# Another order of landing reports and slot releases on the sync engine of a two-layer graph kernel

**Trace summary.** The page is one execution under the profiler, slowest core; times in us unless marked ns, Lnnn a source line. Parts: engine busy times, 40 slices in busy tenths (PEclk is TensorE's granted clock), DMA queues, the critical chain, the costliest instruction groups (busy, mean ns, idle before and its releaser), DMA issues.

```text
span 3605.1 us, 53458 instructions
## 1 busy us (share of the span) xinstructions
PE 2367.4 (66%) x10115; PEld 1747.9 (48%) x10116; DVE 1777.2 (49%) x2976; ACT 697.9 (19%) x2177; POOL 1656.3 (46%) x1820
## 2 busy tenths in 40 slices
PE   2777776877765776788866565666666676565551
PEld 1555554555444654455545454455545454444441
DVE  5665656765655652466654343544435444222225
ACT  3000000000002650233343221432224222000002
POOL 4555555555554555200044444444444444444442
PEclk6788988988886888899988888988889888888886
DMA  3233333333322222233322222222222222222222
GB/s 98 80 108 108 110 104 107 111 107 105 108 89 71 77 79 80 74 96 95 95 63 63 62 64 64 64 64 61 64 63 64 63 64 64 64 63 62 63 63 87
DMA packets 124978, 287.93 MB, mean 80 GB/s; under 512 B 30910, under 2 KB 58550, under 8 KB 124940
## 3 DMA queue, kind: packets, MB, share of 16 engines
q0 software_dynamic: 80016, 219.06, 20.6%
q1 hardware_dynamic: 30884, 42.82, 3.8%
q10 hardware_dynamic: 14040, 25.61, 2.0%
HBM read 254.51 MB, written 32.85 MB: 80 GB/s over the span
## 4 chain that ended last, share of the span: by engine, by line
POOL 20%; DMA 18%; issue 16%; PE 5%; DVE 5%; SPq 4%; ACT 1%; POOLq 0%; DVEq 0%; ACTq 0%
POOL rows L518 20%; DMA rows<-gdram,ids 16%; SPq L373 3%; DMA rows<-in_x_dram,ids 2%; PE ps L1512 2%; PE ps L1484 1%; PE ps L1483 1%; DVE rows L934 1%; DVE rows L936 1%; DVE rows L935 1%; PE ps L1504 1%; DVE st L938 1%; ACT rows L1248 1%; PE ps L1366 0%; DVE rows L974 0%
## 5 line engine op out<-in xcount | busy, mean ns | idle before, releaser
L1366 PE MATMUL ps<-rows,onehot 128*128 x5632 | 1666.5, 456 | 903.4 <-SPq L364 749.7
L1366 PEld LDWEIGHTS ps<-rows,onehot 128*128 128x128 f32 x5632 | 1237.9, 227 | 1283.5 <-issue 1043.4
L518 POOL DMA_INDIRECT rows<-gdram,ids x832 | 788.3, 948 | 762.8 <-SPq L375 539.5
L518 POOL DMA_INDIRECT rows<-in_x_dram,ids x832 | 790.1, 950 | 527.1 <-SPq L375 288.0
L747 DVE TENSOR_TENSOR sums<-sums,ps 128x256 f32 (+1 forms) x552 | 234.0, 424 | 1477.3 <-PE ps L1366 1465.0
L698 DVE SCALAR_TENSOR_TENSOR onehot<-tkey,node_p,ps 128x512 f32<-128x512 f32 (+1 forms) x556 | 493.9, 888 | 39.6 <-issue 35.9
L1215 ACT ACTIVATE rows<-rows,a 128x128 f16<-128x128 f16 x624 | 190.7, 388 | 875.8 <-DVE rows L691 875.8
L691 DVE TENSOR_TENSOR sums<-ps,sums 128x800 f16<-128x800 f32 (+1 forms) x157 | 217.4, 1412 | 5.1 <-issue 5.1
L1180 ACT COPY sums<-ps 128x256 f32<-128x256 f32 x49 | 18.2, 372 | 930.9 <-PE ps L1415 918.4
L1215 ACT ACTIVATE rows<-rows,b 128x128 f16<-128x128 f16 x624 | 189.4, 386 | 0.0
L529 POOL TENSOR_TENSOR rs<-ve,neg_half 128x1 f32 x49 | 26.5, 541 | 325.7 <-DVE ve L941 325.7
(11 more groups left out here) (264 smaller groups left out, 1768.4 us busy)
## 6 DMA issues: line engine op xcount, KB each, us to landing
xpd<-sums ACTq DMA_DIRECT2D x48, 384.0 KB, 2.8
rows<-xpd SPq DMA_DIRECT2D x48, 384.0 KB, 3.1
rows<-in_x_dram,ids POOLq DMA_INDIRECT x832, 2.8
rows<-gdram,ids POOLq DMA_INDIRECT x832, 2.7
xt<-in_x_dram ACTq DMA_DIRECT2D x48, 128.0 KB, 2.1
xt<-in_x_dram SPq DMA_DIRECT2D x48, 128.0 KB, 2.0
gdram<-sums SPq DMA_DIRECT2D x48, 128.0 KB
out_dram<-sums SPq DMA_DIRECT2D x6, 896.0 KB
```

Source lines behind the costliest of these rows:

```text
L518: pool.indirect_dma_start(rows[:, at:at + D], None, source, bass.IndirectOffsetOnAxis(ap=ids[:, p, s * h + k:s * h + k + 1], axis=0)).then ...
L1366: prod = M.matmul(ps[:, h, 0:width], onehot[:, u, k, :], rows[:, bass.ds(at + k * stride, width)], start=(k == 0), stop=(k == q - 1))
```

**Old kernel.**

- median of 3 runs: 3609.03 us (3607.24 to 3610.11)
- the profiled execution's own time: 3606.85 us
- its span, first to last instruction: 3605.1 us
- TensorE busy (products): 2367.4 us, 66% of the span
- VectorE busy: 1777.2 us, 49%
- ScalarE busy: 697.9 us, 19%
- GpSimd busy: 1656.3 us, 46%
- mean granted clock of TensorE: 0.846 of full speed

**Task.**

```python
def layer0(h, relvectors, w_ih, w_hh, b_ih, b_hh, edge_src, edge_dst, edge_rel):
    msg = h[edge_src] + relvectors[edge_rel]
    red = jax.ops.segment_sum(msg, edge_dst, num_segments=h.shape[0])
    return gru_cell(red, h, w_ih, w_hh, b_ih, b_hh)

def layer1(x, W, edge_index):          # src, dst = edge_index with loops added
    deg_rsqrt = jax.lax.rsqrt(degree(src))
    vals = deg_rsqrt[src] * deg_rsqrt[dst]
    h = x @ W.T
    return jax.ops.segment_sum(vals[:, None] * h[dst], src, num_segments=N)

x = layernorm(x + layer0(x, ..., src, dst, edge_type))
x = layernorm(x + layer1(x, W, stack([src, dst])))
```

**Change tried.** In `groups`, before, all 4 slots' first landings are reported, and then each release of group g is followed by the report of group g + 4, the group that the release itself lets GpSimd fetch. After, the first 2 landings are reported, each release of group g is followed by the report of group g + 2, and the last two reports stand behind the loop. The number of waits, reports and releases is the same, and so are the ring, the groups and all that the other engines do.

```diff
             def groups(n, table, count, ring, h, steps):
 
-                for s in range(ring):
-                    arrived(n, 0, s, h)
+                arrived(n, 0, 0, h)
+                arrived(n, 0, 1, h)
                 sp.wait_ge(s_plan_rd, n + 1)
                 with sp.Fori(0, count // ring - 1) as i:
                     for s in range(ring):
                         done = sp.value_load(table[0:1, bass.ds(i * ring + s, 1)], min_val=1, max_val=steps)
                         sp.wait_ge(s_mm[n], done)
                         sp.sem_inc(s_free[n], 1)
-                        arrived(n, i + 1, s, h)
+                        arrived(n, i + (s + 2) // ring, (s + 2) % ring, h)
+                for s in range(2, ring):
+                    arrived(n, count // ring - 1, s, h)
```

**Estimate beforehand.** The prediction took GpSimd to be stopped by the order of SP's queue. Savings of 279 us (stage 1) and 435 (stage 3) off 3606.85 gave 2893; clock allowances made 2915, and 2 us for the median 2917, range 2860 to 3060.

**Outcome.** Change in run time: -19.7%.

The changed kernel takes **2898.61 us** (median of 4 runs, 2896.15 to 2901.16) against 3609.57 for the kernel before (4 runs, 3607.24 to 3610.11): ratio 0.8031, 95% interval 0.8017 to 0.8045. The forecast was 2917 with a range of 2860 to 3060. The profiled execution's span is 2894.4 us, before 3605.1: 710.7 less, where the sum of the prediction said 714.

The account below looks back on a forecast made before the run.

Parts of the forecast that it names:

- Stage 1, groups: Counting and sorting in stage 1: GpSimd's gathers set 10.02 us a group, 731.5 us for 73 groups, not 13.37 each.
- The planning pause and the permuting steps: Stage 1: VectorE's pause stays, and the 24 permuting steps, held by the loop through ScalarE, save 0 us.
- The last 16 steps: End of stage 1, after the permuting: 84 us where it was 122.3, so 38 saved.
- Stage 3, the batch loop: Stage 3 while batches run: a chain through VectorE, ScalarE and TensorE limits four steps to 13.4 us, from 17.0.
- The allowances for the clock: Time added for TensorE at half clock behind waits: 12 us for one in six of 60 batches, 10 in stage 1.
- The signs: Marks expected in the new profile: stage 1 ends near 1185 us, stage 3's gathers start near 1544, last step near 2850.
- SP's path at nothing: SP's way from landing to next gather, 1.65 us, costs nothing because TensorE has a group in hand; uncovered, at most 515 us.
- (a): Rival, chance 0.15: TensorE stays at half clock behind short waits, batch loop 14.9 us, total 3070 us.
- (b): Rival, chance 0.06: in stage 3 GpSimd is the bound everywhere, not the batch loop; 656 us saved there, total 2695.
- (d): Rival, chance 0.02: SP becomes the bottleneck as reports behind releases come late; at 2.5 us a group, total 3680 us.
- (e): Rival, chance 0.02: GpSimd's stop is a limit of its own queue, not the release; time stays 3609 us.
- (c): Rival, chance 0.05: gathers lengthen beside a denser VectorE, from 0.95 to 1.24 us, 246 us more, total 3160.

**Why the prediction was right, point by point.**

- **The mechanism held.** GpSimd stopped because each release stood in SP's queue behind the report of a landing just ordered. Moved apart, gathers run over the bounds of groups at 1.25 us, and both distances two and three give the same time.
- **Stage 1, groups.** The reasoning was right, the size 0.09 us short: 10.11 a group, not 10.02, so 737.9 us for 731.5. Gathers had a mean of 0.956 us there and not 0.950; releases held GpSimd only 1.5 us in all behind the first. The step behind it, at 847.91, came 1.85 us after group 77's start, as reckoned (1.9).
- **The planning pause and the permuting steps** stayed within 0.8 us each. The loop through ScalarE is what bounds the permuting: batches two steps behind took 42 us off it (209.2 to 167.3).
- **The last 16 steps** took 88.7 us for 84. The term that was mis-sized is the release of the first slot: the first gather came 9.3 us after 1107.16 (at 1116.48), where 5.7 + 1 were taken. The last step itself took 6.25 for 5.3.
- **Stage 3, the batch loop.** Taken 13.4, measured 13.36, and 13.3 to 13.5 in all 57 periods of the one-for-four batches. The chunks with batches came within 0.3 and 2.7 us of their sums. That it is a chain and not work was shown by moving the batch behind the fourth step.
- **Chunk 3** took 253.0 for 260: the allowance of 4 us for its start wasn't needed, and with full slots it began ahead.
- **The allowances for the clock** were the largest error. In stage 3, 12 us were allowed for one in six of the 60 one-for-four batches at half clock; all 60 ran at 1.60 us, nearly all behind waits of 1.85 us. Five of the 18 batches at the chunks' starts took 2.29 to 2.96. The length of the wait alone does not tell which: in chunk 1 one behind 3.58 us took 1.60 and one behind 3.60 took 2.96, and already in the kernel before one behind 3.12 us took 1.60, which the prediction passes over.

```profile
1923.21 1.60 PE L1454 MATMUL ps<-rows 128*128 128x208 f16 x16 [3.58 <-ACT rows L1217]
...
1938.81 2.96 PE L1454 MATMUL ps<-rows 128*128 128x208 f16 x16 [3.60 <-ACT rows L1217]
```

  In stage 1 the 10 allowed match the 10 that were missing (269 saved for 279), but only by size, which was luck: the causes are those above. What is left of the distance is the 12 not needed, 4.2 that stage 3 gave beyond its 435, and the 3.3 outside the table, less 0.8 of stage 2: 2917 less 18.7 is 2898.3, and the median is 2898.61.
- **The signs.** Stage 1 ended at 1195.8 us and stage 3's gathers began at 1555.8, for near 1185 and 1544: these marks left out the 10 allowed for the clock. The last step came at 2826.8, for near 2850.
- **SP's path at nothing** was right, its bound wrong: uncovered it costs 0.2 to 0.3 us a group, not up to 1.65. The chain of the earlier trace rows in the kernel before, between the landing at 3212.39 and the gather at 3214.04, shows why:

```profile
3212.48 0.03 SPq L364
...
3213.23 0.02 SPq L375
...
3213.28 0.76 issue
```

  The report was raised 0.12 us behind the landing. Most of the rest is the table read and GpSimd's own 0.76 us ahead of its gather. At a distance of one group neither stands between the last step of a group and the report that TensorE waits for.

Of the rivals, (a) fell with batches at full clock and 1.00 granted in the window; no period of the loop came near 14.9. (b) fell with the period of 13.36; the batch moved by one step shows what would have been its time, 2712 for its 2695, and that its condition wasn't met. (d) fell with the runs on SP's path: even one group ahead with two reads more, 2956 is far from 3609. (Its own sum, 2917 + 780, is 3697 and not 3680.) (e) fell at once. (c) fell too: the gathers of stage 1 had these durations in the changed kernel (ns min/median/max, then issue to landing):

```profile
L520 POOL DMA_INDIRECT rows<-in_x_dram,ids x832: 941/947/1364, 56.2 to 1185.5; - x167
...
DMA to landing us min/median/max: 2.6/2.8/7.4
```

The median is 947 ns against 946, the mean 954 against 950 (from the page), and only the worst rose, from 1240 to 1364. The Trainium skill's "SBUF — State Buffer", section "SBUF: two separate sides", would have a VectorE operation that holds both ports lock out the writing of GpSimd's descriptors. At VectorE 92% busy no lengthening of that kind is seen. Which of its port modes VectorE's operations used, no run here shows, so the runs do not speak against the page's rule itself, only against its biting here.

Two expectations of the experiments missed. At a distance of one group, 50 to 200 us were expected; 0.5 to 0.8 us a group had been taken as uncovered, and 0.2 to 0.3 were, which the batch loop mostly absorbed. With the batch last, 2760 to 2780 was expected for 2712: TensorE's own turn of four steps and a batch had been put at 11.2 us and is 10.37, so a period lost 3.0 us and not 2.0 to 2.3.

**What to carry to other kernels.**

Where one in-order queue both reports arrivals and gives slots back, look at which arrival stands ahead of each release: if it is the one that the release before it set off, only one slot at a time is being filled, as here with a ring of four. Once it is another arrival, the distance hardly matters as long as the queue's own path is short: here one, two and three groups gave the same time, and with a longer path through the queue two still did while one lost 55 us. After such a change look for the next chain, and try it again where it had been no bound: one line that gave nothing before gave 186 us behind it.

**What the runs showed of the hardware.**

- With a group landed and its report held back in SP's queue until the last step of the group before, TensorE stood 0.43 to 0.53 us between the two steps, where it stands 0.26 between steps of one group. Two more table reads on SP made it 1.55 to 1.67, some 0.55 us a read.
- With more than one group of gathers in the air the time from issue to landing had nearly the same median, 2.8 us (before 2.7), but a worst of 7.4 (before 4.7), while the traffic of the window rose from 108 to 146 GB/s.
- Waits of 1.85 us ahead of each batch, one every 13.4 us, left the granted clock at full speed: 16 matmuls in 1.60 us. The mean granted clock rose from 0.846 to 0.928, and the steps' busy time fell by 232 us with it. Being busier in the mean is not the whole of it: the kernel with the batch last is 78% busy on TensorE with a mean clock of 0.925, the one with two more reads at distance one 71% with 0.944.
